# An attention and mixture-of-experts layer: the routing taken into the attention loop, q and k stored in 3 KB rows

**Profiler page.** The page is one execution under the profiler, slowest core; times in us unless marked ns, Lnnn a source line. Parts: engine busy times, 40 slices in busy tenths (PEclk is TensorE's granted clock), DMA queues, the critical chain, the costliest instruction groups (busy, mean ns, idle before and its releaser), DMA issues. The chain is left out here.

```text
span 1317.8 us, 26091 instructions
## 1 busy us (share of the span) xinstructions
PE 1130.2 (86%) x8596; PEld 828.1 (63%) x8596; DVE 775.9 (59%) x1700; ACT 737.4 (56%) x1500; POOL 576.2 (44%) x665
## 2 busy tenths in 40 slices
PE   5888569888888888888679996199999999999996
PEld 3676524444444444444245554199999999999996
DVE  4656356666666666666156767166656656656653
ACT  4655405555555555555523232187777777777774
POOL 3667502332232222223236777434355555446452
PEclk9988859999999999999975556599999999999998
DMA  4776596657666765678253332179999999999993
GB/s 138 213 216 200 176 155 104 103 97 119 105 103 104 122 101 95 119 160 203 85 136 98 112 104 64 34 221 341 335 326 343 331 330 340 328 333 340 329 331 85
DMA packets 229224, 249.64 MB, mean 189 GB/s; under 512 B 86750, under 2 KB 200621, under 8 KB 229139
## 3 DMA queue, kind: packets, MB, share of 16 engines
q1 hardware_dynamic: 210482, 227.29, 62.9%
q0 software_dynamic: 17472, 20.46, 8.2%
q10 hardware_dynamic: 1188, 0.85, 0.2%
HBM read 201.89 MB, written 45.88 MB: 188 GB/s over the span
## 5 line engine op out<-in xcount | busy, mean ns | idle before, releaser
L885 DVE TENSOR_REDUCE negm<-ps 128x1 f32<-128x512 f32 (+4 forms) x416 | 259.3, 647 | 182.6 <-PE ps L732 157.9
L846 ACT ACTIVATE pt<-ps 128x512 f32<-128x512 f32 (+1 forms) x352 | 189.5, 564 | 209.8 <-PE ps L770 209.3
L1247 POOL DMA_INDIRECT out_rows<-yg,tab x64 | 149.6, 2337 | 216.0 <-DMA out_rows<-yg,tab 192.2
L1281 PE MATMUL ps<-xgT,w_sb 128*128 128x128 f32 x2048 | 240.8, 276 | 0.0
L1281 PEld LDWEIGHTS ps<-xgT,w_sb 128*128 128x128 f32 x2048 | 235.4, 193 | 0.1
L688 POOL TENSOR_SCALAR_AFFINE_SELECT pt<-pt 128x512 f32<-128x512 f32 x128 | 80.0, 637 | 253.0 <-ACT pt L846 253.0
L1365 DVE TENSOR_TENSOR w_lo<-w_sb,w_hi 128x2048 fp32r<-128x2048 f32 x64 | 146.7, 2292 | 61.0 <-ACT w_hi L1330 61.0
L1330 ACT CAST w_hi<-w_sb 128x2048 fp32r<-128x2048 f32 x64 | 121.6, 1900 | 88.5 <-PE ps L1298 88.4
L730 PE MATMUL ps<-ks,qs 96*128 96x384 bf16 (+3 forms) x512 | 145.3, 317 | 24.6 <-DMA ks<-k_parts 21.3
L1335 ACT ACTIVATE hT<-ps,b1T 128x128 f32<-128x128 f32 x512 | 146.3, 369 | 9.8 <-PE ps L1281 3.6
L1296 PE MATMUL ps<-w_hi,h_hi 128*128 128x256 f32 x512 | 151.4, 296 | 0.0
(11 more groups left out here) (156 smaller groups left out, 1855.6 us busy)
## 6 DMA issues: line engine op xcount, KB each, us to landing
w_sb<-in_L_ffn_w SPq DMA_DIRECT2D x128, 1024.0 KB, 7.7
qs<-q_parts SPq DMA_DIRECT2D x32, 384.0 KB, 5.3
q_parts<-parts SPq DMA_DIRECT2D x72, 128.0 KB
qs<-q_parts SPq DMA_DIRECT2D x32, 256.0 KB, 6.1
k_parts<-parts SPq DMA_DIRECT2D x48, 128.0 KB
ks<-k_parts SPq DMA_DIRECT2D x32, 192.0 KB, 5.8
x_sb<-in_x SPq DMA_DIRECT2D x8, 512.0 KB, 7.7
v_rows<-va SPq DMA_DIRECT2D x8, 512.0 KB, 7.3
```

The source lines that it names most:

```text
L846: act.activation(dst, src, ACT.Exp).then_inc(b_exp, 1)
L885: dve.tensor_reduce(dst, src, AX.X, ALU.max, negate=True).then_inc(a_max, 1)
L1247: pool.indirect_dma_start(out=out, out_offset=bass.IndirectOffsetOnAxis(ap=tab[:, a.s - 1, 0:1].bitcast(U32), axis=0), in_=yg[:, a.u], in_ ...
L1281: mm = pe.matmul(ps[:, 2 + 2 * (a.u % 2) + n // 4, (n % 4) * P:(n % 4 + 1) * P], w1_sb[:, a.u, c, n * P:(n + 1) * P], xgT[:, a.u % 2, c, : ...
```

**Starting point.**

| | us |
|---|---|
| median of 3 runs (lowest, highest) | 1319.53 (1316.91, 1350.31) |
| the profiled execution: its own time / its span | 1319.54 / 1317.8 |
| PE / PEld busy | 1130.2 / 828.1 |
| DVE / ACT / POOL busy | 775.9 / 737.4 / 576.2 |
| first route transpose on PE, first expert matmul on PE | 661.26, 853.14 |

**Reference program.**

```python
x = x + xattn(layernorm(x), ctx)      # x: 8 x 512 x 256; ctx: 8 x 64 x 128; 16 heads of 16
#   xattn: (causal_softmax(q k^T / 4) v  +  softmax(cq ck^T / 4) cv) @ Wp + bp
x = x + moe(layernorm(x))             # 64 experts of 256 -> 1024 -> 256, the top 3 per token
#   moe: logits = xf @ gate_w + gate_b; top 3, softmax over them;
#   place of a token = how many earlier ones chose the same expert; at most 128 per expert
#   out[token] += gate * (gelu(xf @ w1[e] + b1[e]) @ w2[e] + b2[e])
```

**Change tried.** The stage `route` is gone as a block. Its work for one token tile stands in each iteration of `attend`, 7 to 12 iterations (`LAG`, `DEPTH`) behind the iteration of the same number, so the loop has 32 + 12 steps instead of 32 + 3. The attention's output stays in SBUF (`y_all`) and no y goes to DRAM. The projection, logits and places share one PSUM bank (`R_BANK`), the transposes another (`T_BANK`). The comparisons with the expert numbers and the sums go from DVE to POOL.

q, k and cq are stored with the three parts of a channel side by side, one transfer a chunk with 3 KB rows; loads take pieces of 1 KB. For the token tiles 2 and 3 the mask is no longer added by a matmul, but by the DVE operation that takes the maximum. In `project`, the normalisation of a batch is done a batch earlier. The first four experts' weights are loaded in the steps after the last attention iteration.

The core of the diff, in the order: sizes, stores of the projection, loads and experts' weights (SP), scores by query (PE), maxima (DVE), and then the steps of POOL, PE and DVE. There m, b and o stand 1, 2 and 3 iterations behind, and r[i] stands LAG + i behind:

```diff
     TOTAL = B * U
-    QK_LOADS, C_LOADS = 6, 5
-    A_BANK, B_BANK, M_BANK, O_BANK = 0, 2, 4, 6
+    LAG, DEPTH = 7, 6
+    EXTRA = LAG + DEPTH - 1
+    QK_LOADS, C_LOADS = 7, 6
+    A_BANK, B_BANK, T_BANK, R_BANK, O_BANK = 0, 2, 4, 5, 6
...
+                for n, (kind, oc) in enumerate(CHUNKS):
+                    store_parts(chunk(b, n), qk_d[b, U // KC * oc:U // KC * (oc + 1), (0, 2, 1)[kind]].rearrange("u g d i n -> u (g d) (i n)"))
...
+                sp.dma_start(dst[0:R].rearrange("p w g n -> p (w g) n"),
+                             src.rearrange("w g d i n -> (d i) (w g) n")).then_inc(qk_in[a.u], 16)
+                for i, (qi, ki) in enumerate(((0, 1), (1, 2), (0, 2))):
+                    rows = slice(R + i * D, R + (i + 1) * D)
+                    sp.dma_start(dst[rows, Q:K].rearrange("p w g n -> p (w g) n"),
+                                 src[Q:K, :, :, qi].rearrange("w g d n -> d (w g) n")).then_inc(qk_in[a.u], 16)
+                    sp.dma_start(dst[rows, K], src[K, :, :, ki].rearrange("g d n -> d g n")).then_inc(qk_in[a.u], 16)
...
-                if a.s > TOTAL - U and a.exists:
-                    load_expert(sp, w1, w2, w1_sb, w2_sb, w_in, a.u, a.u)
+                if 0 <= a.s - TOTAL < U:
+                    load_expert(sp, w1, w2, w1_sb, w2_sb, w_in, a.s - TOTAL, a.s - TOTAL)
...
-                        mm = pe.matmul(ps[:, bank, i * w + t * P:(i + 1) * w], identb[:], maskb[:], start=False, stop=True)
+                        if t < 2:
+                            mm = pe.matmul(ps[:, bank, i * w + t * P:(i + 1) * w], identb[:], maskb[:], start=False, stop=True)
...
+                if 3 <= k < 11:
+                    dve.tensor_tensor_reduce(out=masked_scores[:, k % 3, 0:w], in0=ps[:, bank, 0:w], in1=tri[:, S - w:S], scale=-1.0,
+                                             scalar=-LOW, op0=ALU.add, op1=ALU.min, accum_out=m[:, h * NT + t:h * NT + t + 1]
+                                             ).then_inc(a_max, 1)
...
                 if m.exists:
                     split_maxima(m)
+                if a.back(LAG + 5).exists:
+                    scatter(a.back(LAG + 5))
                 if b.exists:
                     mask(b, 0)
                     mask(b, 1)
                 if o.exists:
                     add_outputs(o)
                 if b.exists:
                     mask(b, 2)
                     mask(b, 3)
+                if a.back(LAG + 1).exists:
+                    deviation(a.back(LAG + 1))
+                if a.back(LAG + 3).exists:
+                    compare(a.back(LAG + 3))
+                    choose(a.back(LAG + 3))
...
+                    if k == 1 and r[1].exists:
+                        projection(r[1])
+                    if k == 4 and r[0].exists:
+                        y_by_channel(r[0], m)
+                    if k == 6 and r[3].exists:
+                        gate_logits(r[3])
+                    if k == 7 and r[2].exists:
+                        normal_by_channel(r[2])
+                    if k == 11 and r[4].exists:
+                        places(r[4])
...
+                    if k == 1 and r[2].exists:
+                        shifted(r[2])
+                    if k == 2 and r[1].exists:
+                        residual(r[1])
+                    if k == 5 and r[1].exists:
+                        between()
+                        dve.bn_stats(stats[:], x1[:, (r[1].s - 1) % 3])
+                    if k == 8 and r[1].exists:
+                        between()
+                        dve.bn_aggr(mv[:, r[1].u % 2], stats[:])
+                    if k == 8 and r[3].exists:
+                        largest(r[3])
+                    if k == 9 and r[3].exists:
+                        dve.drain()
+                        largest_index(r[3])
+                    if k == 11 and r[1].exists:
+                        between()
+                        variance(r[1])
+                if r[4].exists:
+                    pick(r[4])
+                    dve.drain()
+                    place_rows(r[4])
```

More of the change, by code:

```diff
@@ new lines, in layer_kernel, with sb @@
+        with ExitStack() as first:
+            def sb(name, shape, dt):
+                return first.enter_context(nc.sbuf_tensor(name, shape, dt))
+            qk = sb("qk", [P, U, 3, G, S], BF16)
+            cks = sb("cks", [P, 2, H, SC], BF16)
+            vs = sb("vs", [P, U, NT, 2, D, G], F32)
+            cvs = sb("cvs", [P, 2, 2, U, 2, D, 2], F32)
+            maskb = sb("maskb", [P, P], BF16)
+            tri = sb("tri", [P, S], F32)
+            wp_sb = sb("wp_sb", [P, KC, C], F32)
+            gw_sb = sb("gw_sb", [P, KC, E], F32)
+            bp_sb = sb("bp_sb", [PARTS, C], BF16)
+            gb_sb = sb("gb_sb", [PARTS, E], BF16)
+            route_weights = [(wp_sb, Wp.rearrange("(c p) n -> p c n", p=P)), (gw_sb, gate_w.rearrange("(c p) n -> p c n", p=P)),
+                             (bp_sb, bias_d[:, BP]), (gb_sb, bias_d[:, GB, 0:E])]
+            project(nc, ps, ident, identb, x, ctx, Wk, bk, Wq, bq, Wv, bv, Wck, bck, Wcq, bcq, Wcv, bcv, bp, gate_b, b2, bias_d,
+                    qk_d, ck_d, v_d, cv_d, xn_d, tab_d, out, qk, cks, vs, cvs, maskb, tri)
+            w1_sb = whole.enter_context(nc.sbuf_tensor("w1_sb", [P, U, KC, F], F32, side="right"))
+            w2_sb = whole.enter_context(nc.sbuf_tensor("w2_sb", [P, U, FC, C], F32, side="right"))
+            attend(nc, ps, ident, identb, qk, cks, vs, cvs, maskb, tri, qk_d, ck_d, v_d, cv_d, w1, w2, w1_sb, w2_sb, w_in,
+                   route_weights, x, wp_sb, gw_sb, bp_sb, gb_sb, xn_d, tab_d, out)
@@ L212, in tile, with part @@
             return NT + NT * b + t
[L214 to L222, removed]
+        def part(kind, i):
+            return PARTS - 1 - i if kind in (K, CK) else i
         @blk.sync
@@ L291, in _ @@
                 for n in range(NCH):
-                    if n == 0 and b + 1 < B:
-                        deviations(b + 1)
-                    third_part(chunk(b, n))
+                    third_part(chunk(b, n), CHUNKS[n][0])
+                    if n == 1 and b + 2 < B:
+                        deviations(b + 2)
                     if b == 1 and n == 2:
@@ L407, in first_part, with second_part @@
                 act.wait_ge(chunk_psum, g + 1)
[L409 to L416, removed]
+                wait(act, parts_out[g % RING], 16 * used(g))
+                act.activation(parts[:, g % RING, part(kind, 0)], ps[:, BANKS[g % 4], :], ACT.Identity,
+                               bias=scaled[:, BIAS[kind], oc:oc + 1]).then_inc(first_ready, 1)
+            def second_part(g, kind):
                 act.wait_ge(rest_ready, g + 1)
-                act.copy(parts[:, g % RING, 1], rest[:, g % RING]).then_inc(second_ready, 1)
+                act.copy(parts[:, g % RING, part(kind, 1)], rest[:, g % RING]).then_inc(second_ready, 1)
             def first_weight(i):
@@ L451, in _ @@
                     if n > 0:
[L452 to L454 removed]
+                        second_part(chunk(b, n - 1), CHUNKS[n - 1][0])
                 if b + 1 < B:
                     first_x(b + 1)
[L457 removed]
+                second_part(chunk(b, NCH - 1), CHUNKS[NCH - 1][0])
+                if b + 2 < B:
+                    normalise(b + 2)
         @blk.vector
@@ L486, in subtract_first @@
                 wait(dve, parts_ready, g - RING + 1)
-                dve.scalar_tensor_tensor(out=rest[:, g % RING], in0=ps[:, BANKS[g % 4], :], scalar=scaled[:, kind, oc:oc + 1],
-                                         in1=parts[:, g % RING, 0], op0=ALU.add, op1=ALU.subtract).then_inc(rest_ready, 1)
+                dve.scalar_tensor_tensor(out=rest[:, g % RING], in0=ps[:, BANKS[g % 4], :], scalar=scaled[:, BIAS[kind], oc:oc + 1],
+                                         in1=parts[:, g % RING, part(kind, 0)], op0=ALU.add, op1=ALU.subtract).then_inc(rest_ready, 1)
             def values(done, t, b_sb):
@@ L542, in _ @@
                     subtract_first(chunk(b, n), kind, oc)
-                    if n == 0 and b + 1 < B:
-                        shifts(b + 1)
+                    if n == 0 and b + 2 < B:
+                        variances(b + 2)
+                    if n == 3 and b + 2 < B:
+                        shifts(b + 2)
                 if b + 1 < B:
@@ L578, in attend @@
         o_sb = sb("o_sb", [P, 2, S], F32)
-        recip = sb("recip", [P, 2, NT * G], F32)
+        recip = sb("recip", [P, 2 * NT * G], F32)
         y2 = sb("y2", [P, 2, NT * G, D], F32)
-        y_sb = sb("y_sb", [P, 2, NT, G * D], F32)
-        passed = sem("passed")
+        y_all = sb("y_all", [P, 2, NT, C], F32)
+        one = sb("one", [PARTS, P], BF16)
+        before = sb("before", [P, P], BF16)
+        ones = sb("ones", [P, P], BF16)
+        expert = sb("expert", [P, E], F32)
+        power = sb("r_power", [P, 1], F32)
+        x_in_sb = sb("x_in_sb", [P, 2, C], F32)
+        yT = sb("yT", [P, 2, KC, P], F32)
+        x1 = sb("x1", [P, 3, C], F32)
```

(216 more changed lines are left out.)

396 lines of the change are left out of this document (84 added, 312 removed).

**Forecast.** It took TensorE, busy 87 of 100 us and pausing for VectorE, to bound the attention, with a serial route behind it. 1319 - 175 + 70 + 50 - 8 = 1256 us, taken as 1245 for shorter VectorE waits; range 1207 to 1280.

**Effect.** Slower: a run takes 13.8% more time than it did.

The changed kernel takes 1503.41 us (median of 4 runs, 1497.3 to 1540.82) beside 1330.82 us of the kernel before in the same runs; the ratio is 1.1378 (95% interval 1.1285 to 1.1472). It is slower by 173 us between the medians, where 74 us less had been forecast. The ratio is that of undisturbed (fast) executions; the profiled one, of 1540.82 us, is a slow one, whose experts took 506 us where they take 463 to 465 us in the other traces, so only its stages ahead of the experts are read.

What follows compares the result with a forecast made beforehand.

Steps and rivals of the forecast that it cites:

- longer rows and the earlier normalisation may save 8 us of the projection: Projection stage: longer rows and the earlier normalisation may save 8 us; loads get shorter pieces but land an iteration ahead.
- Removing the serial route stage: Behind the attention: from the last output at 654 us to the route's end at 826 us, 175 us go.
- nine route steps behind the attention: After the attention: nine pure route steps remain, about 5.5 us each, 50 us added.
- The route inside the attention: Attention loop: with the route in it, 16.4 us an iteration instead of 14.2; 32 x 2.2 = 70 us added.
- 3 us of route: Attention, TensorE: the route's matmuls, scaled to the high clock, add about 3 us an iteration.
- 0.9 us of masks: Attention, TensorE: eight of sixteen mask matmuls go, 220 ns each but partly overlapped, 0.9 us off.
- Fewer mask matmuls also shorten the wait for VectorE: Attention: fewer mask matmuls shorten TensorE's wait for VectorE, so the sum of 1256 us is taken as 1245.
- The way it might end slower: Attention: route's waits on one shared bank stop TensorE every iteration, 20.5 us instead of 14.2, about 1365 us; slower 0.03.

**Why the prediction was wrong.**

The main cause of the measured outcome is the shape of the stores of q, k and cq. The change writes a chunk (128 channels of one batch, 384 KB) as one transfer whose destination counts 2 times 64 rows, and such a transfer ran on two of the sixteen DMA engines: the DMA share was 0.13 at 53 GB/s while almost nothing else ran, and two packets were under way in 86% of the time. 384 KB took about 7 us, while the kernel before produced a chunk in about 2.8 us (six in 16.6 us of a batch). The ring of six buffers for finished chunks filled, ScalarE waited 247 us for stores, and the attention began at 429 us instead of 176 us. With each store issued as two transfers of 64 rows, and nothing else altered, the kernel took 1241.6 us, 0.942 of the kernel before; with the same two transfers, each counted as 4 times 16 rows, it took 1318.7 us.

The Trainium skill, in DMA: Bandwidth & Descriptors, under "Why a DMA increments its semaphore by 16 and not by 1", says that the number of engines is the largest one up to 16 that divides the slowest dimension (the outermost one that isn't 1) of both sides. By that rule it is 8 for the old stores, 2 for the changed ones, 16 for halves of 64 rows, and 4 for halves counted as 4 times 16 rows. The traces agree: 0.13 is two sixteenths; counted as 4 times 16 rows the share was 0.33, the stores of v included, with four packets under way in 71% of the time; the commonest number of packets under way was 8 in the kernel before and 16 with halves of 64 rows. The old stores, halved to 4 heads in the kernel before, made it slower as well: 1384.8 us.

Point by point:

- **Step that failed: "longer rows and the earlier normalisation may save 8 us of the projection".** It judged the store by its longer rows, and didn't look at how the destination was counted. Measured: 253.5 us lost, in a stage that the forecast had as 8 us shorter. Without that fault the saving was nil, too: with the stores in halves the attention began at 175.7 us, before at 175.6 us.
- **Removing the serial route stage: 175 us off, and 50 us for nine route steps behind the attention.** Together 125 us off between the last attention output and the first expert matmul; measured 199.6 us to 84.1 us, 115.5 us off. The remaining steps take 7.9 us, not 5.5 us, and GpSimd sets that: each step has three scatters, the deviation, three comparisons and three sums in a row, with pauses of 0.5 us at most. One step of the kernel with the stores in halves (GpSimd's timeline; start, us, what, idle before):

```profile
705.57 1.07 POOL L772 DMA_INDIRECT slot_table<-row,slot  x1 [0.53 <-issue]
706.94 0.99 POOL L772 DMA_INDIRECT slot_table<-row,slot  x1 [0.30 <-issue]
708.23 0.97 POOL L772 DMA_INDIRECT slot_table<-row,slot  x1 [0.30 <-issue]
709.23 0.58 POOL L749 TENSOR_TENSOR r_rstd<-r_base,r_power 128x1 f32<-128x1 f32 x1
709.79 0.25 POOL L754 TENSOR_SCALAR neg_top<-top 128x1 f32<-128x1 f32 x1
710.02 1.29 POOL L758 TENSOR_SCALAR hot<-expert,top_i 128x64 f32<-128x64 f32 x3
711.71 0.32 POOL L763 TENSOR_TENSOR pair<-hot 128x64 f32<-128x64 f32 x1 [0.41 <-issue]
712.17 0.32 POOL L765 TENSOR_TENSOR chosen<-pair,hot 128x64 bf16<-128x64 f32 x1
712.63 0.30 POOL L767 TENSOR_TENSOR sofar<-sofar,chosen 128x64 bf16<-128x64 bf16 x1
713.46 1.07 POOL L772 DMA_INDIRECT slot_table<-row,slot  x1 [0.53 <-issue]
```

- **The route inside the attention: 70 us more, 16.4 us an iteration.** The mechanism was right, the size too large: 42 us. The maxima are transposed once an iteration, in the changed kernel from 441.3 to 922.6 us, so 31 iterations take 15.5 us each, beside 14.3 us before. TensorE is busy in 88 of 100 us where it was 87, so its work grew by about 1.25 us an iteration (0.883 x 15.53 less 0.873 x 14.28) and its idle time not at all. The forecast had 2.1 us of work (3 us of route less 0.9 us of masks) and 0.1 us more to make its 16.4 us, so the term that was too large is the work. Its one part with a measured price was right: the projection of a tile takes 1.13 us inside the attention, at a granted clock of 1.00.
- **"Fewer mask matmuls also shorten the wait for VectorE", 11 us.** TensorE's wait for VectorE ahead of the scores was 35.6 us in 14 iterations before; in the changed kernel, from 700 to 900 us (12.9 iterations), it reads

```profile
L826 PEld LDWEIGHTS ps<-qk 96*128 96x128 bf16 x197 | 19.6, 101 | 29.8 <-DVE negm L1074 10.5 <-DVE negm L1087 10.1 <-issue 7.3
...
L1074 DVE CUSTOM_DVE_ANT_0 masked_scores<-ps,tri 128x512 bf16<-128x512 f32 x52 | 35.6, 684 | 16.7 <-PE ps L826 16.6 <-PE ps L837 0.2
```

  20.6 us, 1.6 us an iteration instead of 2.5 us, although VectorE has more to do. That the masks inside the maximum did it was not tried apart. And TensorE's idle time in all, 1.8 us an iteration, is what it was, so the shorter wait gave nothing to the total.
- **The way it might end slower: the shared bank stops TensorE in every iteration, 1365 us.** It didn't; the iteration is 15.5 us, not 20.5 us. (By the forecast's own terms 20.5 us would have made 1388 us: 1319 - 175 + 32 x 6.3 + 50 - 8.) The slower outcome came from the projection, which the forecast had settled in half a sentence.

Without the fault the forecast total would have held, in part by luck: it was 1245 us, and the kernel with only the stores mended takes 1241.6 us. In its trace, against that of the kernel before, the projection saves nothing instead of 8 us, the attention costs 43 us instead of 70 us, and the way from the last output to the experts is 117 us shorter instead of 125 us. Together that is 11 us less than the terms of the forecast, which happens to be what it had taken off its sum for the shorter wait.

**What to carry to other kernels.**

Read a transfer's access pattern from its outermost dimension before its row length: here stores of 384 KB followed one another at about 7 us with 2 there and at 1.7 us with 64 there (six in 10.3 us), at the same rows and bytes. A DMA share that sticks near a few sixteenths (0.13 here) while an engine waits for DMA is the sign to look for; the time that a single transfer keeps the queue is not, since here the first two narrow ones passed it in 0.66 and 0.49 us. And a change with several parts needs a term for each stage that it touches, the stage that seems untouched as well: here the removal of the serial stage, the largest part, worked much as forecast (117 us gained instead of 125 us), and a detail of a store's layout cost 253 us, 3.4 times the net gain of about 75 us that was there without it.

**What the runs showed that was not expected.**

- The masked maximum with its accumulator read costs VectorE as much as the plain one: 684 ns for 512 columns of scores (and 83 ns for the read, which the timeline shows overlapped), beside 683 ns for the reduction before; the mask comes almost free.
- In the kernel before, a 128 KB store in rows of 1 KB, its outermost dimension 8, took 0.97 us of the queue; in halves with 4 there it took 1.5 us. Half the count cost a factor of 1.56, not 2. The traces give a reason: a packet of 1 KB took 46 ns in both, so by estimate 128 KB are 1.47 us on four engines and 0.74 us on eight. The second kernel was held up by four engines; the first was hardly held up by eight, for its ScalarE waited only 1.7 us for stores from 33 to 165 us.
- The narrow stores were not slow packet by packet: those of 3 KB took 121 ns (median) with 2 or 4 outermost, and 162 ns with 64. What the narrow ones lacked was packets under way at the same time.
